# A mixer unit in two parts, its down product a unit later, and a first norm taken from the variance

### What is the reference?

```python
def _rmsnorm(h):
    n = jnp.sqrt(jnp.sum(h * h, axis=-1, keepdims=True))
    return h / jnp.maximum(n, 1e-12) * h.shape[-1] ** 0.5
def _mamba_fallback(h, W_in, conv_w, conv_b, W_out):   # 512 -> 2 x 1024 -> 512
    xp, z = jnp.split(jnp.einsum('btd,ed->bte', h, W_in), 2, axis=-1)
    xc = causal_conv(xp, conv_w) + conv_b              # 4 taps along the tokens, by channel
    return jnp.einsum('bte,de->btd', silu(xc) * silu(z), W_out)
def attn(x, ...):
    x = x + _mamba_fallback(_rmsnorm(x), W_in, conv_w, conv_b, W_out)
    m = jnp.einsum('bte,de->btd', relu(jnp.einsum('btd,ed->bte', _rmsnorm(x), W_mlp1)), W_mlp2)
    return x + m
x = x + attn(_layernorm(x))       # (x - mean) / sqrt(var + 1e-5)
x = x + ffn(_layernorm(x))        # 16 experts, top 6, and a shared expert
```

### What does the change do?

The first norm no longer squares the centred rows: the sum of squares is taken from the variance that the statistics give, and the rows for the transposes are made straight from x. All four batches of x are loaded at the start into the accumulators, where ScalarE centres them in place later. A mixer unit's work on ScalarE and VectorE is cut in two: the taps stay in step U, and the rest (SiLU, product, split) becomes a step V behind the next unit's U. The ring slot is freed by the last tap, the down product comes three units behind the up product, and the scaling of the MLP's norm moves from VectorE to ScalarE. The first up product of a batch waits for the second half of the transposed rows only at its third block. The pieces of the experts' weights begin at unit 8, and 24 of them, not 27, lie in the mixer stage. The core of the diff:

```diff
-FIRST_PIECE, MIX_PIECES = 5, 27
+FIRST_PIECE, MIX_PIECES = 8, 24
...
     before, after = ({n: [] for n in range(ahead + 2)} for _ in range(2))
-    before[0] += [("T", 0, 0, 0), ("T", 0, 0, 1), ("split", 1), ("stats", 1)]
-    after[0] += [("split", 2), ("center", 1)]
-    after[1] += [("squares", 0, 1), ("scale", 0, 1), ("split", 3)]
-    before[3].append(("T", 0, 1, 0))
-    after[2].append(("stats", 2))
-    after[3] += [("T", 0, 1, 1), ("center", 2), ("squares", 0, 2)]
-    after[4].append(("scale", 0, 2))
-    after[5].append(("stats", 3))
-    after[6].append(("center", 3))
-    after[7].append(("squares", 0, 3))
-    after[8].append(("scale", 0, 3))
+    after[0] += [("stats", 1), ("split", 2)]
+    after[1] += [("norm", 1), ("split", 3), ("consts", 1)]
+    after[2].append(("center", 0))
     for b in range(2, NB):
+        after[at[MIX, 0, b, 0] - 5].append(("stats", b))
+        after[at[MIX, 0, b, 0] - 4].append(("norm", b))
+    for b in range(1, NB):
+        after[at[MIX, 0, b, 0] + 1].append(("center", b))
...
-        after[last + 2].append(("squares", 1, b))
-        after[last + 2].append(("scale", 1, b))
+        after[last + 3].append(("squares", 1, b))
+        after[last + 3].append(("scale", 1, b))
...
+    mixed = at[MLP, 0, 0, 0]
+    due = {n: [] for n in range(ahead + 2)}
+    for u in range(ahead - 2):
+        due[u + (3 if u <= mixed else 2)] += down(u)
+
+    steps = [("stats", 0), ("norm", 0), ("split", 0), ("T", 0, 0, 0), ("T", 0, 0, 1), ("consts", 0), ("split", 1)]
     for n in range(ahead):
-        steps += (down(n - 2) if n >= 2 else []) + before[n] + [("U", n, inside.get(n))] + after[n]
+        if n == mixed:
+            steps.append(("V", n - 1, None))
+        steps += due[n] + before[n] + [("U", n, inside.get(n) if n >= mixed else None)]
+        if 0 < n < mixed:
+            steps.append(("V", n - 1, inside.get(n)))
+        steps += after[n]
...
+            def load_first(b):
+
+                src = x[b * TB:(b + 1) * TB, :].rearrange("(t p) d -> p t d", p=P)
+                if b:
+                    sp.dma_start(acc[:, b], src).then_inc(x_here[b], 16)
+                else:
+                    sp.dma_start(acc[:, b, 0:2], src[:, 0:2]).then_inc(x_half, 16)
+                    sp.dma_start(acc[:, b, 2:4], src[:, 2:4]).then_inc(x_here[b], 16)
...
-            load_x(0)
+            load_first(0)
+            load_w(0)
...
+            load_first(1)
...
+            pool.wait_ge(w_ready, 4)
...
+                        if second_half is not None and (m, k) == (0, KD // 2):
+                            pe.wait_ge(freed, second_half)
...
-                if g == 0 and c == 0:
-                    pe.wait_ge(freed, t_item(ph, b, 1) + 1)
+                fresh = g == 0 and c == 0
+                if fresh:
+                    pe.wait_ge(freed, t_item(ph, b, 0) + 1)
...
+                    elif kind == "norm" and step[1]:
+                        b = step[1]
+                        nat_free(0, b)
+                        scales_here()
+                        centered(acc[:, b], nat, norms[:, b, 2, :], norms[:, b, 3, :]).then_inc(nat_ready, 1)
+                    elif kind == "scale":
+                        b = step[2]
+                        scales_here()
+                        for t in range(NT):
+                            ins = act.activation(nat[:, t, :], acc[:, b, t, :], ACT.Copy, scale=small[:, 5, t:t + 1])
+                        ins.then_inc(nat_ready, 1)
                     elif kind == "center":
-                        centered(xin, acc[:, step[1]]).then_inc(x_used, 1)
+                        b = step[1]
+                        act.wait_ge(nat_ready, b + 1)
+                        centered(acc[:, b], acc[:, b], norms[:, b, 0, :], norms[:, b, 1, :]).then_inc(x_centered, 1)
...
-                                           scale=1 / WS)
-                            if step[2] is not None:
-                                split_high(step[2])
-                            act.wait_ge(conv_ready, u + 1)
-                            act.activation(tmp[:, u % 2, :], tmp[:, u % 2, :], ACT.Silu).then_inc(conv_silu, 1)
-                            act.wait_ge(freed, item + 1)
-                            if u >= HSLOTS:
-                                act.wait_ge(tile_done, tiles(u - HSLOTS + 1))
-                            act.activation(hidden[:, u % HSLOTS, 0, 0, :], h32[:], ACT.Copy).then_inc(h_high, 1)
+                                           scale=1 / WS).then_inc(z_ready, 1)
...
+                    elif kind == "V":
+                        u = step[1]
+                        act.wait_ge(freed, item_of[("U", u)] + 1)
+                        act.activation(tmp[:, u % 2, :], tmp[:, u % 2, :], ACT.Silu).then_inc(conv_silu, 1)
+                        if step[2] is not None:
+                            split_high(step[2])
+                        act.wait_ge(h_made, u + 1)
+                        if u >= HSLOTS:
+                            act.wait_ge(tile_done, tiles(u - HSLOTS + 1))
+                        act.activation(hidden[:, u % HSLOTS, 0, 0, :], h32[:], ACT.Copy).then_inc(h_high, 1)
...
+            def norm(b):
+
+                root()
+                link(dve.reciprocal(norms[:, b, 0, :], small[:, 2, :]))
+                dve.scalar_tensor_tensor(out=norms[:, b, 1, :], in0=mv[:, :, 0], scalar=-1.0, in1=norms[:, b, 0, :],
+                                         op0=ALU.mult, op1=ALU.mult)
+                link(dve.tensor_tensor(small[:, 4, :], small[:, 3, :], norms[:, b, 0, :], ALU.mult))
+                link(dve.tensor_scalar(small[:, 4, :], small[:, 4, :], 1e-12, float(D) ** -0.5, ALU.max, ALU.mult))
+                link(dve.reciprocal(small[:, 5, :], small[:, 4, :]))
+                link(dve.tensor_tensor(norms[:, b, 2, :], norms[:, b, 0, :], small[:, 5, :], ALU.mult))
+                ins = dve.scalar_tensor_tensor(out=norms[:, b, 3, :], in0=mv[:, :, 0], scalar=-1.0,
+                                               in1=norms[:, b, 2, :], op0=ALU.mult, op1=ALU.mult)
+                if b:
+                    ins.then_inc(center_ready, 1)
+                    return
+                link(ins)
+                for t in range(NT):
+                    ins = dve.tensor_scalar(nat[:, t, :], acc[:, b, t, :], norms[:, b, 2, t:t + 1],
+                                            norms[:, b, 3, t:t + 1], ALU.mult, ALU.add)
+                ins.then_inc(nat_ready, 1)
...
-            def scale_rows(src):
+            def row_scales():
 
                 root()
-                link(dve.tensor_scalar(small[:, 4, :], small[:, 1, :], 1e-12, None, ALU.max))
-                link(dve.reciprocal(small[:, 5, :], small[:, 4, :]))
-                for t in range(NT):
-                    ins = dve.tensor_scalar(nat[:, t, :], src[:, t, :], small[:, 5, t:t + 1], float(D) ** 0.5,
-                                            ALU.mult, ALU.mult)
-                ins.then_inc(nat_ready, 1)
...
+                dve.reciprocal(small[:, 5, :], small[:, 4, :]).then_inc(center_ready, 1)
...
-            def mixer_unit(u, item, piece_at):
+            def mixer_conv(u):
...
+                    if tap == TAPS - 3:
+                        dve.wait_ge(z_ready, u + 1)
+                ins.then_inc(freed, 1)
+
+            def mixer_hidden(u, piece_at):
+
+                dve.wait_ge(conv_silu, u + 1)
+                if u:
+                    dve.wait_ge(h_ready, gated(u))
+                dve.tensor_tensor(h32[:], tmp[:, u % 2, :], sil[:, u % 2, :], ALU.mult).then_inc(h_made, 1)
                 if piece_at is not None:
                     split_low(piece_at)
-                dve.wait_ge(conv_silu, u + 1)
-                dve.tensor_tensor(h32[:], tmp[:, u % 2, :], sil[:, u % 2, :], ALU.mult).then_inc(freed, 1)
                 dve.wait_ge(h_high, u + 1)
...
+                        if (ph, g) == (MIX, 0):
+                            dve.wait_ge(x_centered, b + 1)
...
```

More of the change, by code:

```diff
@@ L126, in down @@
         return [("D", n), ("evac", n)] if units[n][4] else [("D", n)]
-    steps = [("stats", 0), ("center", 0), ("squares", 0, 0), ("scale", 0, 0), ("split", 0)]
-    for n in range(ahead):
-        steps += (down(n - 2) if n >= 2 else []) + before[n] + [("U", n, inside.get(n))] + after[n]
+    mixed = at[MLP, 0, 0, 0]
[3 more added lines that the diff above has]
+    steps = [("stats", 0), ("norm", 0), ("split", 0), ("T", 0, 0, 0), ("T", 0, 0, 1), ("consts", 0), ("split", 1)]
+    for n in range(ahead):
+        if n == mixed:
[4 more added lines that the diff above has]
+        steps += after[n]
     steps += down(ahead - 2) + [("RT", 0)] + down(ahead - 1) + [("RU", 0), ("RT", 1)]
@@ L146, in layer @@
     item_of = {s: n for n, s in enumerate(items)}
-    LEAD = 2
     N_ITEMS = len(items)
     item_of.update({s: N_ITEMS + n for n, s in enumerate(s[:2] for s in tail if s[0] == "U")})
-    splits = [s[-1] for s in steps if s[0] in ("split", "U") and s[-1] is not None]
```

(139 more changed lines are left out.)

1 line of the change is left out of this document (removed).

### Where does the old version spend its time?

How to read it: one execution, slowest core, us unless ns; L and a number is a source line. 1 busy time by engine, 2 the same in 40 slices (tenths; PEclk the granted TensorE clock), 3 DMA queues, 4 the chain that set the end, 5 groups by cost and what they waited for, 6 DMA issues and landing times.

```text
span 1616.6 us, 26880 instructions
## 1 busy us (share of the span) xinstructions
PE 1524.2 (94%) x8420; PEld 831.4 (51%) x8421; DVE 837.4 (52%) x1579; ACT 584.9 (36%) x879; POOL 411.7 (25%) x446
## 2 busy tenths in 40 slices
PE   4788998999999999998999999899799999999999
PEld 2333443444444444443466666566466666666544
DVE  6677777884443457566344444343344344444344
ACT  3665555643322343331133333233233333333211
POOL 0000000000000005546234444444344444444200
PEclk9899999999999999999999999999999999999999
DMA  4234444447754544101555646777844744444423
GB/s 141 83 118 148 167 168 146 151 166 286 250 205 135 184 168 152 61 28 36 188 134 88 146 84 146 202 206 199 264 84 80 207 87 80 85 83 84 60 76 125
DMA packets 85333, 222.38 MB, mean 138 GB/s; under 512 B 11940, under 2 KB 13476, under 8 KB 84248
## 3 DMA queue, kind: packets, MB, share of 16 engines
q1 hardware_dynamic: 57176, 162.73, 29.3%
q0 software_dynamic: 28096, 58.84, 20.1%
HBM read 140.95 MB, written 80.58 MB: 137 GB/s over the span
## 4 chain that ended last, share of the span: by engine, by line
PE 70%; DVE 14%; DMA 8%; ACT 5%; issue 2%; POOLq 1%; POOL 0%; SPq 0%; ACTq 0%; DVEq 0%
PE ring L731 21%; PE ring L641 19%; PE downs L652 14%; PE downs L750 11%; DMA sums_at<-rows,pair_now 7%; PE ring L720 2%; DVE tmp L1090 2%; PE ring L740 2%; DVE moe L1045 2%; DVE weights L1045 1%; DVE acc L1363 1%; DVE rows L1071 1%; DVE h L1099 1%; PE ring L670 1%; ACT weights L877 1%
## 5 line engine op out<-in xcount | busy, mean ns | idle before, releaser
L641 PE MATMUL ring<-xt,weights 128*128 128x512 f16 x2048 | 472.3, 383 | 20.2 <-DVE h L1099 12.8
L731 PE MATMUL ring<-weights,moe 128*128 x2664 | 417.1, 313 | 1.9 <-POOLq L596 1.1
L652 PE MATMUL downs<-weights,hidden 128*128 128x512 f16 x1408 | 333.6, 386 | 27.3 <-DVE acc L1363 18.5
L641 PEld LDWEIGHTS ring<-xt,weights 128*128 128x128 f16 x2048 | 200.4, 99 | 263.3 <-DVE h L1099 14.7
L731 PEld LDWEIGHTS ring<-weights,moe 128*128 128x128 f16 x2664 | 260.4, 98 | 132.2 <-issue 4.4
L565 POOL DMA_INDIRECT place_at<-pair_i,table_i x96 | 95.5, 995 | 673.8 <-DVE table_i L1202 645.8
L750 PE MATMUL downs<-weights,moe 128*128 x999 | 235.1, 381 | 14.7 <-DVE moe L1288 14.7
L652 PEld LDWEIGHTS downs<-weights,hidden 128*128 128x128 f16 x1408 | 138.5, 99 | 201.4 <-issue 30.8
L606 POOL DMA_INDIRECT sums_at<-rows,pair_now x111 | 177.3, 1597 | 147.4 <-ACT rows L914 103.8
L1288 DVE TENSOR_TENSOR moe<-ring,moe 128x384 f16<-128x384 f32 x111 | 61.9, 558 | 245.8 <-ACT moe L907 245.8
L750 PEld LDWEIGHTS downs<-weights,moe 128*128 128x128 f16 x999 | 97.9, 98 | 109.4 <-issue 17.1
(11 more groups left out here) (172 smaller groups left out, 1176.3 us busy)
## 6 DMA issues: line engine op xcount, KB each, us to landing
staged<-w_moe SPq DMA_DIRECT2D x64, 544.0 KB, 4.7
e_split<-moe SPq DMA_DIRECT2D x64, 544.0 KB, 3.4
weights<-e_split SPq DMA_DIRECT2D x16, 1408.0 KB, 7.4
weights<-e_split SPq DMA_DIRECT2D x16, 768.0 KB, 6.7
rows<-x SPq DMA_DIRECT2D x8, 1024.0 KB, 5.9
staged<-w_mlp SPq DMA_DIRECT2D x8, 1024.0 KB, 9.5
staged<-w_mix SPq DMA_DIRECT2D x8, 768.0 KB, 6.1
staged<-b_moe SPq DMA_DIRECT2D x16, 352.0 KB, 8.7
```

The lines of the kernel that those rows point to most:

```text
L641: mm = pe.matmul(ring[:, 2 * slot + m, :], w_of(pw, w0, P), rows_t(px, k), start=(k == 0 and n == 0), stop=(k == KD - 1 and n == 2))
L652: mm = pe.matmul(downs[:, t, :], hidden[:, hslot, ph, c, t * P:(t + 1) * P], w_of(pw, UP + c * D, D), start=(first and c == 0 and n == 0), ...
L731: mm = pe.matmul(ring[:, m, 0:HE], xs[:, i % 2, px, k * P:(k + 1) * P], expert(j, (2 * k + m) * HE, HE, pw), start=(k == 0 and n == 0), st ...
```

### How fast was the old version?

| | before |
|---|---|
| median of 3 runs | 1616.78 us (1615.99 to 1618.36) |
| the profiled execution's own time | 1618.33 us |
| its span in the trace | 1616.6 us |
| TensorE (PE) busy | 1524.2 us, 94% |
| VectorE (DVE) busy | 837.4 us, 52% |
| ScalarE (ACT) busy | 584.9 us, 36% |

### Faster or slower?

The edit saved 1.0% of the run time.

| | before | after |
|---|---|---|
| median | 1617.4 us (1615.99 to 1618.36, 4 runs) | 1600.65 us (1599.78 to 1601.14, 4 runs) |
| ratio after / before | | 0.9897, 95% interval 0.9879 to 0.9914 |
| the profiled execution's span | 1616.6 us | 1598.1 us |
| VectorE busy | 837.4 us | 816.5 us |
| ScalarE busy | 584.9 us | 595.7 us |

The account below looks back on a forecast made before the run. The prediction took TensorE to bound a mixer unit at 7.77 us, with the VectorE-ScalarE ping-pong adding waits. From 1616.8 us it took 9 us for the start and 38 us for the pace, giving 1570 us, between 1553 and 1590.

Parts of the forecast that it names:

- TensorE bounds a mixer unit at 7.77 us: Mixer stage: TensorE's own work per unit is 5.18 + 2.59 = 7.77 us, so 32 units make 249 us.
- The kernel before takes 9.8 us a unit, so 32 units can each gain: Mixer stage from 26.77 us: it takes 313 us, 9.8 us a unit, the rest over TensorE's bound being the ping-pong.
- Every unit gains 1.2 us, 38 us in sum: Mixer units: the pace falls from 9.8 to 8.6 us a unit, 32 x 1.2 = 38 us.
- Less squares and scaling, VectorE falls under TensorE, so the pace rises: Mixer units: VectorE's work falls from about 7.4 to near 6.8 us a unit, just under TensorE's 7.77.
- The start gains 9 us: Kernel start: transposes begin near 12.7 instead of 20.77 us, and the first up product waits for one half only: 9 us.
- ScalarE and VectorE might run in lockstep, and the kernel slow down: Mixer units: each engine waits for the other, a unit costs over 10 us, time about 1625 us; slower had chance 0.04.
- What the stage gains reaches the end: Behind the mixer stage TensorE is nearly always busy, so the stage's gain should reach the kernel's end.

### Why was the prediction wrong?

Units are counted from 0 by their up products on TensorE: 0 to 31 are the mixer's, those from 32 on the MLP's; a unit starts with its up product.

The main cause of the measured outcome: by the start of unit 12 the cut of the mixer unit and the lighter first norm had put the changed kernel 21.2 us ahead (2.6 us of it a down product put off), units 12 to 23 had next to nothing to gain, and from unit 23 to 35 it lost 4.7 us, because the scaling of the MLP's norm, which the same change moved from VectorE to ScalarE, cost 13.7 us there. With only the scaling put back on VectorE the kernel took 1587.4 us (ratio to before 0.9805, 0.9777 to 0.9833); the changed kernel took 1600.65 us (0.9897). So of the 30 us that the forecast missed, the scaling is 13 us. The rest was overrated: without that loss the change still brings 29.7 us, not 47.

- *TensorE bounds a mixer unit at 7.77 us.* Right: from unit 12 to 23 units start 7.77 us apart.
- *The kernel before takes 9.8 us a unit, so 32 units can each gain.* This is the first step that failed: 9.8 us was a mean over a stage with two paces (and 9.6 us by the right count). Before the change units 12 to 23 already started 7.8 us apart (86.0 us for eleven), at TensorE's bound, and gained 0.5 us together. Only the units ahead of them, with the first norms, and those behind, with the MLP's norms, waited.
- *Every unit gains 1.2 us, 38 us in sum.* Ahead of unit 12 the gain was 21.2 us, start included. With only the mixer unit cut in two it was 12.9 us (and the kernel took 1596.38 us), with all of the change but this cut 14.8 us (1616.06 us): that is more in sum than both together, so they overlap. Which waits they share was not measured.
- *Less squares and scaling, VectorE falls under TensorE, so the pace rises.* The second step that failed: the scaling was taken off VectorE's sum, but its place in ScalarE's line was not looked at. There it takes 2.56 us (1.67 us on VectorE), ahead of the copies that the next unit's taps read (and at the first of these norms ahead of a weight split too). Those taps free the ring slot that the up product behind them needs, as the transposes between take the other slot. VectorE, meant to be relieved, stood idle for 4.43 us ahead of unit 24. From unit 23 to 35 the changed kernel took 124.7 us, before 120.0; with the scaling on VectorE 111.0 us; with only the mixer unit cut in two, which leaves the scaling on VectorE, 111.7 us. Busy sums do not show this. From unit 23 to 32 VectorE's work fell from 8.1 us a unit before to 7.4 us after, under TensorE's 7.77 as forecast, yet units started 10.1 us apart; with the scaling on VectorE it was 7.9 us a unit, and they started 8.8 us apart. Two smaller slips: 30.55 of 40 us is 7.5 us of a 9.8 us unit, not 7.4, and the squares in that stretch (3.2 us) are the MLP's norm's, which stay on VectorE.
- *The start gains 9 us.* The size was nearly right (first up product 10.8 us earlier), the conclusion not: TensorE, next in line for the second batch's transposes, waited 11.35 us, and unit 2 started where it did before. With these transposes a unit later, unit 2 started 10.5 us earlier and unit 12 no earlier at all; with norm and constants moved behind unit 2 as well, unit 12 came 2.5 us earlier. In these orders an early start was worth little, as the next batch's norm takes the same engines in the same first units.
- *ScalarE and VectorE might run in lockstep, and the kernel slow down.* That did not come: from unit 12 to 23 the units stayed at TensorE's pace with the cut.
- *What the stage gains reaches the end.* Right: unit 35 starts 17.0 us earlier, the median fell by 16.7 us.

Of the 13.7 us between the changed kernel and the one with the scaling on VectorE, the clock made a part. Behind waits of 4.96, 2.76 and 2.51 us the up products of units 24, 28 and 32 took 6.99, 7.79 and 7.04 us; with the scaling on VectorE each took 5.35 us. That is 5.8 us; the waits themselves shrank from 11.9 to 4.0 us, 7.9 us. The granted clock of the first of these products was 0.76, of the next one, unit 25's, 1.00. Within the first it was 0.50 up to 239 us and 1.00 from 240 us on. The Trainium skill, "TensorE: Matmul & The Clock Gate", in the section on the HAM clock gate, has two levels, 1.2 and 2.4 GHz, with the lower as the default that work releases. The rows agree: 0.76 is a mean of a part at half speed and a part at full speed.

The scaling on ScalarE takes 2.56 us for four operations of 512 columns, 0.64 us each. The Trainium skill, "ScalarE: Activation LUTs", in the section on what a table load costs, puts such an operation at about 186 ns and 0.833 ns a column, 93 ns more with a scale by pointer and 93 ns less back to back, an estimate of 0.61 us; the trace agrees within 0.03 us. Its cost to the kernel came from its place, not from this price: 2.56 us instead of 1.67 us at each of four norms is 3.6 us, not 13.7 us. That the place is what counts is read from the order in the trace and VectorE's idle 4.43 us; a kernel with the scaling on ScalarE, but further back in its line, was not run.

### What carries over to other kernels?

Before a mean pace is turned into a gain, cut the stage by unit: units that already start at the bound's distance have nothing to give, and the gain of the others has to be read at their waits. An operation that moves to a less busy engine is priced by what it then stands ahead of in that engine's order, not by the busy time that it takes off the other. And a change of several parts is worth trying by its parts: here one part alone was as good as the whole, and the whole without one small move better than either.

### What did the runs show of the hardware that was not expected?

In the changed kernel the waits had an echo: three waits of 2.5 to 5.0 us, 10.2 us together, were followed by up products that took 5.8 us more in sum, at granted clocks of 0.76, 0.67 and 0.75. In the first two the clock stood at 0.50, the 1.2 GHz level, from the start of the product; in the third, unit 32's at 313.10 us, it was still 1.00 up to 314 us and 0.50 only from 315 to 317 us, when TensorE was at work again. Waits of 2.15 and 1.08 us, in the kernel with the scaling on VectorE, left the next up product at its full speed of 5.35 us.

The length of the wait alone does not tell which it will be: in these two kernels a wait of 2.04 us ahead of unit 10 was followed by an up product of 7.04 us at a clock of 0.75, and in the kernel before a wait of 2.48 us ahead of unit 7 by one of 5.35 us at 1.00. What decides between them stays open.
